# Fewer VectorE products in the last unit of a selective scan: three states in place of eight

## What was changed

In the last of the 16 units the set of states whose input VectorE multiplies is (3, 8, 13) in place of (0, 2, 4, 7, 8, 9, 13, 15). The other 13 go by ScalarE's scaling and TensorE's transposes. The two waits that were tied to state 0 of a unit move to the first state of its set.

```diff
 SPREAD = (0, 2, 4, 7, 8, 9, 13, 15)

+SPREAD_OF = {UNITS - 1: (3, 8, 13)}
+

 def is_turned(s):
-    return s % STATE not in SPREAD and s >= AHEAD
+    return s % STATE not in SPREAD_OF.get(s // STATE, SPREAD) and s >= AHEAD
...
             else:
-                if n == 0:
+                if n == min(SPREAD_OF.get(u, SPREAD)):
                     pe.wait_ge(sem("m_split"), u + 1)
...
                     if not is_turned(s):
-                        if k == 0:
+                        if k == min(SPREAD_OF.get(u, SPREAD)):
                             dve.wait_ge(sem("m_du"), u + 1)
```

## The computation

```python
dt = softplus(dbl[..., :DT_RANK] @ dt_proj_w.T + dt_proj_b)
Bm = dbl[..., DT_RANK:DT_RANK + D_STATE]
Cm = dbl[..., DT_RANK + D_STATE:]
dA = exp(dt[..., None] * A)
dBu = (dt * xc)[..., None] * Bm[:, :, None, :]

def step(h, inp):
    dA_t, dBu_t, C_t = inp
    h = dA_t * h + dBu_t
    return (h, einsum('bdn,bn->bd', h, C_t))
_, ys = scan(step, h0, (dA, dBu, Cm))
y = (ys + xc * D) * silu(z)
return y @ out_proj_w.T
```

## Where the time went without the edit

| | us |
|---|---|
| median of three runs | 1246.98 (1245.37 to 1247.15) |
| the profiled execution's own time | 1247.27 |
| its span in the profile | 1245.3 |
| VectorE busy | 1022.9 (82%) |
| TensorE busy | 963.4 (77%) |
| GpSimd busy | 948.7 (76%) |
| ScalarE busy | 896.3 (72%) |

### Its profile

How to read it: one execution, slowest core, us unless ns; L and a number is a source line. 1 busy time by engine, 2 the same in 40 slices (tenths; PEclk the granted TensorE clock), 3 DMA queues, 4 the chain that set the end, 5 groups by cost and what they waited for, 6 DMA issues and landing times.

```text
span 1245.3 us, 17154 instructions
## 1 busy us (share of the span) xinstructions
PE 963.4 (77%) x5961; PEld 731.6 (59%) x5961; DVE 1022.9 (82%) x1350; ACT 896.3 (72%) x1620; POOL 948.7 (76%) x541
## 2 busy tenths in 40 slices
PE   5789999998998998999998876718093578786381
PEld 2366776776776776776776765617091346575371
DVE  6499999999999999999999999988035999843231
ACT  2699999999999999999999987333042566634130
POOL 2299999999999999999999998865743454344553
PEclk9799999999999999999999989855596789878586
DMA  5224424434433333323323324240212000000015
GB/s 158 69 73 134 130 83 129 129 85 128 128 84 96 93 84 98 94 82 99 93 82 99 92 82 122 80 162 23 63 42 78 1 1 1 1 18 18 33 57 149
DMA packets 76565, 101.91 MB, mean 82 GB/s; under 512 B 7256, under 2 KB 40920, under 8 KB 76096
## 3 DMA queue, kind: packets, MB, share of 16 engines
q1 hardware_dynamic: 73408, 94.46, 26.0%
q0 software_dynamic: 3072, 6.36, 1.5%
HBM read 85.49 MB, written 15.30 MB: 81 GB/s over the span
## 4 chain that ended last, share of the span: by engine, by line
DVE 34%; PE 25%; issue 21%; ACT 8%; POOL 7%; DMA 2%; POOLq 0%; DVEq 0%; SPq 0%; ACTq 0%
DVE r L1368 16%; DVE PS L1362 7%; PE PS L688 3%; PE PS L667 3%; PE PS L724 3%; PE PS L424 2%; ACT work L866 2%; POOL dispatched L434 2%; PE PS L413 2%; ACT wo L850 2%; PE PS L1247 2%; POOL wi L1019 2%; ACT rows_out L598 2%; PE PS L1231 2%; PE PS L763 1%
## 5 line engine op out<-in xcount | busy, mean ns | idle before, releaser
L1019 POOL TENSOR_TENSOR wi<-r,work 128x1024 f32<-128x1024 f32 x256 | 600.7, 2364 | 49.9 <-DVE r L1368 49.7
L1368 DVE TENSOR_TENSOR_SCAN r<-wo,PS 128x1024 f32<-128x1024 f32 x256 | 573.3, 2275 | 6.1 <-PE PS L667 1.6
L688 PEld LDWEIGHTS PS<-ident,wi 128*128 128x128 f32 x2048 | 234.2, 141 | 84.6 <-issue 65.8
L688 PE MATMUL PS<-ident,wi 128*128 128x128 f32 x2048 | 270.3, 275 | 4.4 <-POOL wi L1019 2.7
L866 ACT ACTIVATE work<-work,bT 128x256 f32<-128x256 f32 x508 | 215.3, 496 | 0.2
L850 ACT ACTIVATE wo<-work,acols 128x510 f32<-128x510 f32 x256 | 169.2, 711 | 8.0 <-DVE r L1368 5.6
L850 ACT ACTIVATE wo<-x,acols 128x510 f32<-128x510 f32 x256 | 167.6, 711 | 1.6 <-DVE x L1347 1.3
L667 PE MATMUL PS<-ident,work 128*128 128x128 f32 x1016 | 139.1, 281 | 37.3 <-DVE r L1368 36.7
L667 PEld LDWEIGHTS PS<-ident,work 128*128 128x128 f32 x1016 | 114.2, 143 | 55.0 <-DVE r L1368 54.4
L724 PE MATMUL PS<-xT,w_misc 128*128 128x512 f32 x256 | 126.0, 610 | 1.9 <-ACT xT L641 1.7
L434 POOL DMA_INDIRECT dispatched<-rows_out,put_at x64 | 62.0, 969 | 36.6 <-DVE rows_out L521 19.2
(11 more groups left out here) (190 smaller groups left out, 1773.9 us busy)
## 6 DMA issues: line engine op xcount, KB each, us to landing
work<-c_rows SPq DMA_DIRECT2D x256, 256.0 KB, 3.3
x<-x_in SPq DMA_DIRECT2D x8, 512.0 KB, 5.7
combined<-slots SPq DMA_DIRECT2D x4, 1024.0 KB, 6.1
r<-combined SPq DMA_DIRECT2D x8, 512.0 KB, 6.2
dispatched<-slots SPq DMA_DIRECT2D x2, 1040.0 KB, 7.1
work<-dispatched SPq DMA_DIRECT2D x8, 260.0 KB, 3.6
wi<-wi_in SPq DMA_DIRECT2D x1, 2048.0 KB, 8.1
wo<-wo_in SPq DMA_DIRECT2D x1, 2048.0 KB, 12.6
```

Of the source, the lines that this page charges most:

```text
L688: last = nc.tensor.matmul(y4[:, i, h, :], hC[:, s % RING, UT * h + P * i:UT * h + P * i + P], ident[:], start=(n == 0 and i % 2 == 0 and h ...
L1019: nc.gpsimd.tensor_tensor(halves_of(hC[:, s % RING]), halves_of(hs[:, s % RING]), Cs[:, s % C_RING, :].rearrange("p (h t) -> p h t", h=1). ...
L1368: nc.vector.tensor_tensor_scan(hs[:, s % RING, way], dA[:, s % RING, way], flat(X[s % 2])[:, way], 0.0, ALU.mult, ALU.add).then_inc(sem("m ...
```

## On the chip

Run time stayed within half a per cent, down by 0.4%.

| | us |
|---|---|
| before, median of 17 runs | 1246.86 (1245.29 to 1251.06) |
| changed, median of 17 runs | 1243.26 (1237.73 to 1245.89) |
| ratio, 95% interval | 0.996 (0.9947 to 0.9972) |
| the profiled execution of the changed kernel | 1239.26, span 1237.2 |

The kernel became faster by 3.6 us in the medians. The ratio over all runs stands for 5.0 us, its interval for 3.5 to 6.6 us. The profiled execution is one of the changed kernel's fastest, so the 8.1 us between the two spans (1245.3 and 1237.2) overstates the change. What can be compared is the stretch in which the change acts.

The account below looks back on a forecast made before the run. VectorE was taken to bound the last unit: five products, 6.15 us, leave its queue, state 9's counts nothing, so four products, 4.9 us, come off nearly whole, giving 1242.2 us, range 1239.8 to 1245.2.

Parts of the forecast that it names:

- VectorE bounds the unit: Last unit, 756.95 to 804.82 us: VectorE sets the pace and idles only once, 1.56 us, for TensorE.
- the product of state 9 is hidden in VectorE's wait for TensorE: Before state 11's scan, 7.2 us after state 8's: dropping state 9's product only lengthens VectorE's wait for TensorE.
- only four count: VectorE's queue, last unit: states 0, 2, 4, 7 and 15 less the new 3, four products, save 4.9 us.
- GpSimd ends about 4 us earlier: Last unit: GpSimd needs 42.3 us for 16 products and two additions, so ends about 4 us earlier, not 4.9.
- the statistics behind the last scan cover this: After VectorE's last scan: its statistics cover GpSimd's smaller gain, about 4 us against 4.9.
- ScalarE has room: Last unit: 20 more scalings of about 0.42 us, 8.5 us on 27.8, give 36.3 us in about 43.
- TensorE has room: Last unit: TensorE's extra transposes take 1.04 us a state against scans of 2.2 us.
- The slow clock: TensorE, last unit: turned states cost 3.9 us, six add 10 us, ending near 1252 us; slower kernel given 0.05.
- The sum: Whole kernel: what follows the unit starts 4.9 us earlier, nearly all of it kept at the end; 1242.2 us predicted.

## Review

### Why the forecast was right in the sum and wrong in two of its steps

Two stretches are compared here, counted from VectorE's first work in the last of the 16 scan units. "The unit" runs to the end of its last scan. "The tail" runs from there to the last unit's gating product, the VectorE product that takes in the finished sum over the states.

The main cause of the outcome: five products of 1.23 us left VectorE's queue, which set the pace of the last unit, and the scans' end came 7.5 us earlier from the unit's start; but the gating product hangs on GpSimd's last product, and that came only 3.96 us earlier. From the unit's start to the gating product the stretch fell from 58.01 to 53.97 us, 4.04 us. GpSimd waits for VectorE up to state 8 and then runs 23 us without a pause, so it gained only from the three products fewer ahead of that point, 3.79 us. A kernel in which only state 9's product was taken off VectorE shows the tie: the scans ended 2.46 us earlier, GpSimd's last product 0.16 us and the gating product 0.25 us. With GpSimd's two additions in the unit and two behind it cut to 8 of 128 channels in both kernels, the change took 6.22 us out of the stretch.

- That VectorE bounds the unit: right. Its queue was busy but for 1.56 us, and with the change the unit fell from 47.87 to 40.34 us.
- That the product of state 9 is hidden in VectorE's wait for TensorE and is worth nothing, so that only four count, 4.9 us: this step failed. It asked for a wait of about 2.8 us once that product is gone. The three profiled kernels without it waited 0.36 or 0.37 us; the three with it waited 1.56, 1.80 and 0.56 us. With state 9 alone turned, the unit fell by 2.46 us; with its product alone put back into the changed kernel it grew by 2.70 us. The forecast kept the durations of the old trace (1.97 us for state 10's input, 3.59 us for the output projection), but those were times at the lower clock, and the change altered what came ahead of them. With eight transposes for state 9 in place of one matmul, and 1.61 and 1.48 us without work ahead of the inputs of states 9 and 10 in place of 3.37 and 1.13, the granted clock from 780 to 790 us was 1.00 (2.4 GHz) in place of 0.53 (mostly 1.2 GHz), the projection took 1.95 us, and the wait shrank to 0.36 us. So the scans gained 7.5 us and not 4.9. The size of the wait is not firm: the kernel before with short additions, whose TensorE work is the same, waited 0.56 us and not 1.56. The Trainium skill's page "TensorE: Matmul & The Clock Gate", section "What's actually happening", has the clock set by how busy TensorE has been recently; the trace agrees, with the granted clock of 0.53 behind 3.37 us without work and of 1.00 behind gaps of at most 1.6 us.
- That GpSimd ends about 4 us earlier: right, 3.96 us. That the statistics behind the last scan cover this: this step failed. They are not independent of GpSimd. In the changed kernel three 128x8 instructions of them took 1.81, 2.40 and 2.36 us in place of 0.17, each ending with a GpSimd instruction; in the kernel before two, of 0.56 and 2.39 us. Together the waits cost 6.1 us in place of 2.7, which is the tail's growth of 3.5 us. With short additions a single one was held up, by 0.34 us, and the tail fell from 13.63 to 7.86 us. The Trainium skill's page "SBUF — State Buffer", section "Who interferes with whom", says that VectorE's `tensor_scalar` can take the port pair that it shares with GpSimd, and that the later one is blocked for the whole instruction. The trace agrees in the times: the `TENSOR_SCALAR` of 128x8 waited up to 2.3 us, while the statistics of 128x128 beside it kept their 1.62 us for eight. No run here shows that it is these ports.
- Had those waits not been there, the gating product could not have followed the scans by the full 7.5 us either, as the transposes that it reads also stand behind GpSimd's last product. In the changed kernel they ran from 805.76 to 807.70 us; the first four of the eight, which are enough for the first half of the gating product, ended at about 806.8, against its start at 809.73. An estimate, with 7.55 us for undisturbed statistics as in the kernel before with short additions: without the waits the gating product would begin about 2.9 us earlier in the changed kernel and 2.6 us earlier in the kernel before, and the change would be worth about 4.4 us in place of 4.04. So it is GpSimd's end that caps the gain, by either path. No run took away the waits alone, as short additions also let GpSimd end earlier.
- That ScalarE has room, 36.3 us in a unit of 43: right in the sum, 33.2 us in a unit of 40.3, and no scan waited for it. But the room lay all at the end. From the unit's start to 789.7 us, where its work there ended, ScalarE was busy 33.2 of 33.9 us.
- That TensorE has room: right in the unit. The slow clock that would have made it the limit did not come there, as its gaps got shorter; it came behind the scans, with a granted clock of 0.50 from 800 to 810 us, where TensorE's work did not end last.
- The sum: 4.9 us forecast, 4.04 us in the trace's stretch, 3.6 us between the medians (5.0 us by the ratio). Two errors of opposite sign lie in it: the scans gained 2.6 us more than forecast (7.5 against 4.9), and the tail took back 3.5 us where nothing was expected. That the sum came out near is in part luck.

What stays open: how much of the 3.6 us between the medians is due to the later stages. From the gating product to the end the six profiled runs took 427.5 to 430.7 us, with no order that follows the change. There is one profiled run of each kernel, so the stretches above have no interval of their own.

### What to carry to other kernels

When the leading engine is relieved, count the next queue from the same starting point: here GpSimd, with 42 us of work in a unit of 48, gave 4.0 us of the 7.5 us that the scans gained. Look for the point from which it no longer pauses: what is saved behind that point doesn't reach it. A duration of TensorE that was read at the lower clock is not a constant; ask what the change puts ahead of it. One state's eight transposes in place of a product of 1.2 us were worth 2.5 to 2.7 us here, or 1.5 us against the kernel whose wait happened to be short. And small VectorE instructions behind a long run of GpSimd's are no filler that covers for it: look at whether they end exactly where GpSimd's do. An engine's share of busy time over a whole unit can hide a full stretch: ScalarE was busy 33.2 us of a unit of 40.3, and these lay in its first 33.9 us.

### What the runs showed of the hardware

- A VectorE `TENSOR_SCALAR` of 128x8 elements that takes 0.17 us alone took up to 2.40 us while GpSimd ran 128x1024 products or additions, and ended with GpSimd's instruction. The same happened behind products and behind additions; batch-norm statistics and aggregates were not held up (1.62 to 1.65 and 0.64 us for eight, in every one of the six kernels).
- With long additions the gating product started at nearly the same distance from the end of GpSimd's last product, however long the scans took: 7.33 us before, 7.24 with state 9 turned, 7.25 changed, 7.35 with state 9's product back; with short additions it was 5.09 in both kernels.
- The projection of 16 matmuls took 1.95 us at a granted clock of 1.00, and 3.59, 3.62 and 2.58 us where TensorE's clock was low at its start; 2.58 us was the kernel before with short additions, which has the same TensorE work as the one with 3.59.
